# Attention and scan tree: value products at the end of the next step, root and reciprocal on folded sums

## The chip, the cores and the metric

One NeuronCore of a Trainium2 chip runs the whole model in one launch. The metric is the device time of the launch in microseconds, median of several runs; lower is better. TensorE is called PE in the profile, VectorE DVE, ScalarE ACT, GpSimd POOL and SyncE SP (its DMA queue SPq).

## What is computed

Six layers follow each other on x of 4 x 1024 x 128. Two of them matter here. The attention has 16 heads of 8 columns:

```python
q = rms_norm(proj(Wq), qn_w)
k = rms_norm(proj(Wk), kn_w)
v = proj(Wv)
scores = jnp.einsum('bhnd,bhmd->bhnm', q, k) * scale
attn = jax.nn.softmax(scores, axis=-1)
out = jnp.einsum('bhnm,bhmd->bhnd', attn, v)
return out.transpose(0, 2, 1, 3).reshape(B, N, D) @ Wo.T
```

The scan runs over the 1024 positions with a combine that normalises:

```python
def combine(left, right):
    z = left @ P1.T + right @ P2.T
    return z * jax.lax.rsqrt(jnp.mean(z * z, axis=-1, keepdims=True) + EPS)
h = jax.lax.associative_scan(combine, seq, axis=1)
```

The other four are mixture layers (routing, gathered rows, gated products); the change doesn't touch them.

## The kernel before

The program is a sequence of stages, each a block in which every engine runs its own list, with semaphores between them. There is no planner: the order on an engine is the order of the code.

**stage_attention** (L1151) works on 32 pairs of heads (4 batches x 8 pairs), each in 8 steps of 128 keys. In a step TensorE makes four by_key products (L1320), two heads by two halves of 512 queries, in the order ORDER = ((1, 0), (1, 1), (0, 0), (0, 1)); each goes to one of SLOTS = 3 PSUM slots of ps_p, and a product waits until the exponential three places back is done (s_e). ScalarE takes the exponential of each slot into pT (L1292). Beside each by_key product stands a by_query product (L1307), which works three steps ahead (LEAD) on the other row half of the array and fills ps_s, 1024 columns for each of two heads; VectorE reduces it to the negative maximum of each query (L1263). After the eighth step's maxima, GpSimd splits them in two bf16 parts (L1232, L1234), TensorE turns them (maxT, L1329, ahead of step MAX_AT = 6), ScalarE copies them (evac_max, L1273), and SP writes them as two more rows of QT (rows, L1203). The value products (values, L1341) take the pT of a step: four products of 9 columns, on four column strips of the array, summed over the eight steps in ps_o. They are issued in the middle of the next step, behind the second by_key product. evac_out (L1275) copies a finished ps_o to oT; it stands behind the exponentials of step 0 of the next pair; the first values of that pair wait for it (s_oe). SP stores oT in 8 transfers (L1195, L1197) behind the 12 loads of the pair three ahead (load_pair, L978, L979).

**stage_scan_tree** (L2044) runs 27 combines (scan_combines): up the tree 4 of 512 columns, 2 of 512, then 512, 256, 128 and so on to 4; down 4, 12, 28, 60, 124, 252, 508, 2 of 510 and 4 of 512. Each combine has a z product of two accumulated parts (L2096, L2097), a square on ScalarE (L2112), a sum over the partitions by a product with ones (L2102), which puts the same sum in every partition, a root (L2116), a reciprocal (L2134) and the product of z with it (L2136). Root, reciprocal and product are all on [128, columns]. A combine waits for those it reads (need). The function pipeline issues z of the next combine ahead of the sum of this one where the next doesn't need it. GpSimd copies columns of one level to the next (L2127). SP has no work in this block. The stage behind it multiplies by Wc, with four 128x128 products a chunk (L2196).

Of the kernel before, what the change touches and what calls it, by code (L numbers as in the profile page):

```python
# [1150 lines left out]
def stage_attention(nc, sems, K, A):  # L1151
# [4 lines left out]
    with st:  # L1156
# [110 lines left out]
        def _(act):  # L1267
# [15 lines left out]
            for i in range(PAIRS):  # L1283
                for s in range(PT_):
                    if s == MAX_AT and i + 1 < PAIRS:
                        evac_max(i + 1)
                    if PT_ * i + s >= 2:
                        act.wait_ge(s_pv, PT_ * i + s - 1)
                    for n in range(4):
                        k = turn(i, s, n)  # L1290
                        act.wait_ge(s_p, k + 1)
                        nc.scalar.activation(pT[:, (s % 2) * 4 + n, :], ps_p[:, k % SLOTS, :], ACT.Exp,  # L1292
                                             scale=SCALE).then_inc(s_e, 1)
                    if s == 0 and i:
                        evac_out(i - 1)
# [3 lines left out]
        def _(pe):  # L1299
# [54 lines left out]
            for i in range(PAIRS):  # L1354
                for s in range(PT_):
# [3 lines left out]
                    for h in range(2):  # L1359
                        for half in range(2):  # L1360
                            by_key(i, s, 2 * h + half)
                            if j < PAIRS:
                                by_query(j, t, h, half)
                        if h == 0 and (i or s):
                            values(*((i, s - 1) if s else (i - 1, PT_ - 1)))
# [678 lines left out]
def stage_scan_tree(nc, sems, K, Q):  # L2044
# [4 lines left out]
    with st:  # L2049
        m = Pool_(nc, st, sems, "sc")  # L2050
        sq = m.sb("sq", [P, RING, CW])
        eps = m.sb("eps", [P, 1])
        ps_z = m.ps("ps_z", [P, RING, CW])
        ps_m = m.ps("ps_m", [P, RING, CW])
# [5 lines left out]
        s_rc = m.sem("s_rc")  # L2060
        s_o = m.sem("s_o")
        s_cp = m.sem("s_cp")
        block = st.enter_context(nc.Block())
        combines, copies = scan_combines()

# [4 lines left out]
        def flat(t, g):  # L2070
            _, per, n = combines[g][:3]
            return t[:, g % RING, 0:per * n].rearrange("p (b n) -> p b n", n=n)

        def cols(t, g):
            _, per, n = combines[g][:3]
            return t[:, g % RING, 0:per * n]

        def pipeline(first, second):

            for g, (*_, need, _) in enumerate(combines):  # L2080
                if g and need == g:
                    second(g - 1)
                first(g)
                if g and need < g:
                    second(g - 1)
            second(len(combines) - 1)

        @block.tensor
        def _(pe):
# [10 lines left out]
            def sums(g):  # L2100
                pe.wait_ge(s_sq, g + 1)
                nc.tensor.matmul(cols(ps_m, g), K["ones"][:, :], cols(sq, g), start=True, stop=True  # L2102
                                 ).then_inc(s_m, 1)
            pipeline(z, sums)

        @block.scalar
        def _(act):
            act.wait_ge(s_eps, 1)
# [5 lines left out]
            def roots(g):  # L2114
                act.wait_ge(s_m, g + 1)
                nc.scalar.activation(cols(sq, g), cols(ps_m, g), ACT.Sqrt, bias=eps[:, 0:1],  # L2116
                                     scale=1.0 / D).then_inc(s_rt, 1)
            pipeline(squares, roots)
# [11 lines left out]
        def _(dve):  # L2130
            nc.vector.memset(eps[:, :], SCAN_EPS).then_inc(s_eps, 1)
            for g, (b, per, n, _, _, dst, _, _) in enumerate(combines):
                dve.wait_ge(s_rt, g + 1)
                nc.vector.reciprocal(cols(sq, g), cols(sq, g)).then_inc(s_rc, 1)  # L2134
                dve.wait_ge(s_rc, g + 1)
                nc.vector.tensor_tensor(out=view(dst, b, per, n), in0=flat(ps_z, g), in1=flat(sq, g),  # L2136
                                        op=ALU.mult).then_inc(s_o, 1)

# [62 lines left out]
def stage_scan(nc, sems, W, K, XY):  # L2201
    st = ExitStack()
    with st:
# [4 lines left out]
        stage_scan_tree(nc, sems, K, Q)  # L2208
# [84 lines left out]
def host_arrays(i):  # L2293
# [22 lines left out]
    a["wpt"] = c(a["wp"].transpose(0, 2, 1))  # L2316
    a["wc"] = c(np.asarray(i["L1_attn_Wc"]).T)
# [26 lines left out]
```

## Time and profile before

| | |
|---|---|
| median of 3 runs | 1826.41 us (1825.33 to 1830.8) |
| profiled execution | 1841.09 us, its span 1839.4 us |
| TensorE | 1359.4 us busy, 74% of the span |
| VectorE | 1194.8 us, 65% |
| ScalarE | 825.1 us, 45% |
| GpSimd | 292.3 us, 16% |
| attention, its 256 steps | about 361 to 1051 us of the span |
| scan tree | 1526 to 1672 us |

The share of busy time is an average over stages with different bounds. The attention and the tree are to be read each by itself: first which engines rest and behind what, then the timeline of one step or one combine, in which each start is followed back to the end that allowed it. In a timeline row the first number is the start, the second the time that the row covers (several instructions where it says x4), and the bracket holds the idle time of the engine before it and who ended it. A product of f32 operands shows as two records each. The strip of the page cuts the span in 40 slices of 46 us.

### The profile page before, as it was taken

To read this page: it belongs to the slowest core of one execution; us is meant where nothing else is said; L and a number is where in the kernel's file an instruction comes from. 1 tells how busy PE (TensorE), PEld (TensorE's weight loads), DVE (VectorE), ACT (ScalarE), POOL (GpSimd) and SP (SyncE) were. 2 spreads that over 40 slices of the span, in tenths; PEclk is the share of its full clock that TensorE was granted. 3 is DMA by queue.
4 is the path that set the end of the run, shared out by engine and by line. 5 is a ranking of instruction groups with operands and counts; after the bars stand their busy time and mean duration, and the time that the engine had idled before them with its cause. 6 is when DMAs were issued, how large, how long until landed. Compare 5 with 4: busy or idle time off the path is not lost. (4 is left out here: it accounts for less than half of the span.)

```text
span 1839.4 us, 25816 instructions
## 1 busy us (share of the span) xinstructions
PE 1359.4 (74%) x8200; PEld 647.7 (35%) x8201; DVE 1194.8 (65%) x2145; ACT 825.1 (45%) x1693; POOL 292.3 (16%) x432
## 2 busy tenths in 40 slices
PE   4769866788888888888888757999871666555456
PEld 4446534111111111111111045666561452323425
DVE  5424367788888888888888064344468456238753
ACT  3122235288888888888888513222340121111202
POOL 0611333121022002200000003311601200000030
PEclk9989878599999999999999666999975788566578
DMA  7111111111111221111210034111100000000001
GB/s 260 40 41 51 36 45 19 15 21 23 22 22 24 25 25 23 23 22 23 25 25 6 4 100 136 35 46 43 47 3 9 2 4 0 0 0 1 1 9 47
DMA packets 47020, 59.98 MB, mean 33 GB/s; under 512 B 14560, under 2 KB 33632, under 8 KB 45760
## 3 DMA queue, kind: packets, MB, share of 16 engines
q1 hardware_dynamic: 41088, 45.49, 11.9%
q0 software_dynamic: 5824, 13.12, 2.4%
q8 instruction: 60, 0.98, 0.2%
q14 instruction: 48, 0.39, 0.1%
HBM read 26.32 MB, written 16.25 MB: 23 GB/s over the span
## 5 line engine op out<-in xcount | busy, mean ns | idle before, releaser
L1263 DVE TENSOR_REDUCE at_negm<-at_ps_s 128x1 f32<-128x1024 f32 x512 | 606.0, 1220 | 74.0 <-PE at_ps_s L1307 70.2
L1292 ACT ACTIVATE at_pT<-at_ps_p 128x512 f32<-128x512 f32 x1024 | 535.9, 603 | 140.7 <-PE at_ps_p L1320 140.7
L1320 PE MATMUL at_ps_p<-a_QT,a_KT 50*128 50x512 bf16 x1024 | 319.0, 390 | 53.2 <-ACT at_pT L1292 27.9
L1307 PE MATMUL at_ps_s<-a_KT,a_QT 48*128 48x512 bf16 x1024 | 342.4, 396 | 5.6 <-DVE at_negm L1263 3.0
L1341 PE MATMUL at_ps_o<-at_pT,a_vx 128*9 128x512 f32 x2048 | 275.7, 611 | 39.4 <-ACT at_oT L1280 21.0
L1320 PEld LDWEIGHTS at_ps_p<-a_QT,a_KT 50*128 50x128 bf16 x1024 | 75.7, 94 | 392.1 <-ACT at_pT L1292 365.1
L1232 POOL TENSOR_TENSOR at_mp<-at_negm,g_zero 128x16 bf16<-128x16 f32 x32 | 6.9, 215 | 628.0 <-DVE at_negm L1263 462.1
L2134 DVE RECIPROCAL sc_sq<-sc_sq 128x512 f32<-128x512 f32 (+14 forms) x27 | 55.0, 2036 | 77.6 <-ACT sc_sq L2116 77.6
L1307 PEld LDWEIGHTS at_ps_s<-a_KT,a_QT 48*128 48x128 bf16 x1024 | 75.5, 94 | 66.6 <-DVE at_negm L1263 49.2
L1341 PEld LDWEIGHTS at_ps_o<-at_pT,a_vx 128*9 128x9 f32 x2048 | 31.6, 89 | 114.4 <-ACT at_pT L1292 107.4
L2096 PE MATMUL sc_ps_z<-s_E,g_XY 128*128 128x512 f32 (+14 forms) x54 | 31.3, 670 | 51.9 <-DVE s_E L2136 49.7
L822 DVE TENSOR_TENSOR fbx_gu<-fbx_ps_b,fbx_sg 128x352 f32<-128x352 f32 x36 | 18.9, 525 | 60.4 <-ACT fbx_sg L798 60.4
L822 DVE TENSOR_TENSOR fax_gu<-fax_ps_b,fax_sg 128x352 f32<-128x352 f32 x36 | 18.9, 525 | 60.3 <-ACT fax_sg L798 60.3
L1804 ACT ACT_TABLE_LOAD x2 | 2.6, 1283 | 120.0 <-PEq L1619 120.0
L2112 ACT ACTIVATE sc_sq<-sc_ps_z 128x512 f32<-128x512 f32 (+14 forms) x27 | 11.4, 422 | 96.6 <-PE sc_ps_z L2097 96.6
L571 POOL DMA_INDIRECT Hs<-fb_H,fb_slot x32 | 30.9, 967 | 124.8 <-SPq L539 115.4
L571 POOL DMA_INDIRECT Hs<-fa_H,fa_slot x32 | 31.5, 985 | 64.2 <-SPq L539 54.7
L798 ACT ACTIVATE fbx_sg<-fbx_ps_a 128x352 f32<-128x352 f32 x36 | 16.7, 463 | 50.6 <-PE fbx_ps_b L864 50.6
L798 ACT ACTIVATE fax_sg<-fax_ps_a 128x352 f32<-128x352 f32 x36 | 16.7, 463 | 50.4 <-PE fax_ps_b L864 50.4
L2127 POOL COPY s_E<-s_E 128x4 f32<-128x4 f32 (+9 forms) x10 | 5.5, 553 | 212.1 <-DVE s_E L2136 211.9
L864 PE MATMUL fax_ps_a<-g_w,fax_hsT 128*128 x72 | 31.8, 525 | 6.3 <-ACT fax_hsT L791 3.8
L864 PE MATMUL fbx_ps_a<-g_w,fbx_hsT 128*128 x72 | 31.9, 526 | 6.2 <-ACT fbx_hsT L791 3.9
(487 smaller groups left out, 2322.7 us busy)
## 6 DMA issues: line engine op xcount, KB each, us to landing
g_xwgu<-xwgu SPq DMA_DIRECT2D x4, 1536.0 KB, 18.2
a_QT<-a_parts SPq DMA_DIRECT2D x64, 48.0 KB
a_KT<-a_parts SPq DMA_DIRECT2D x64, 48.0 KB
g_xwd<-xwd SPq DMA_DIRECT2D x4, 768.0 KB, 20.8
g_w<-w SPq DMA_DIRECT2D x2, 1408.0 KB, 7.5
Hs<-far_zb SPq DMA_DIRECT2D x4, 640.0 KB, 14.4
Ys<-far_zb SPq DMA_DIRECT2D x4, 640.0 KB, 18.2
fax_hs<-Hs SPq DMA_DIRECT2D x18, 128.0 KB
```

What stands on the lines that cost most here:

```text
L571: nc.gpsimd.indirect_dma_start(out=F["Hs"][:, :], out_offset=at, in_=H[:, t, :], in_offset=None).then_inc(s_sc, 16)
L798: nc.scalar.activation(sg[:, w, :], ps_a[:, w, 0:I], ACT.Silu).then_inc(s_s, 1)
L822: nc.vector.tensor_tensor(out=gu[:, w, 0:I], in0=ps_b[:, w, 0:I], in1=sg[:, w, :], op=ALU.mult).then_inc(s_gu, 1)
L864: last = nc.tensor.matmul(ps[:, w, 0:I], hsT[:, w, :], wx[:, ds(e, 1), :].rearrange("p o i -> p (o i)"), start=True, stop=True)
L1263: nc.vector.tensor_reduce(out=negm[:, u, at:at + 1], in_=ps_s[:, h, :], axis=AX.X, op=ALU.max, negate=True).then_inc(s_mx, 1)
L1292: nc.scalar.activation(pT[:, (s % 2) * 4 + n, :], ps_p[:, k % SLOTS, :], ACT.Exp, scale=SCALE).then_inc(s_e, 1)
L1307: mm = nc.tensor.matmul(ps_s[:, h, half * CW:(half + 1) * CW], QT[r, i % RING, t * P:(t + 1) * P], KT[r, i % RING, half * CW:(half + 1) * ...
L1320: nc.tensor.matmul(ps_p[:, k % SLOTS, :], KT[r, i % RING, s * P:(s + 1) * P], QT[r, i % RING, half * CW:(half + 1) * CW], start=True, stop ...
L1341: last = nc.tensor.matmul(ps_o[g:g + DH + 1, :], vx[:, b * H + 2 * hp + h, s, :], pT[:, (s % 2) * 4 + n, :], start=(s == 0), stop=(s == PT ...
L2096: nc.tensor.matmul(flat(ps_z, g), Y[:, 0, :], view(left, b, per, n), start=True, stop=False)
L2112: nc.scalar.activation(cols(sq, g), cols(ps_z, g), ACT.Square).then_inc(s_sq, 1)
L2134: nc.vector.reciprocal(cols(sq, g), cols(sq, g)).then_inc(s_rc, 1)
```

## The change

In the attention, the values of step s-1 are issued behind all four by_key and by_query products of step s instead of behind the second, and the copy of ps_o moves from behind step 0 of the next pair to behind the second exponential of its step 1.

In the tree, each combine of 256 columns or more is called wide (15 of 27). Its sum is made as four products of a quarter of the columns each, with 32 columns of ones, onto four groups of 32 partitions of ps_m. Root and reciprocal then run on [128, columns / 4]. Four products with selection matrices (selq, 256 KB, loaded in this stage) spread the four quarters over all partitions in ps_b, ScalarE copies that to SBUF (rb), and the last product reads it from there. The other combines keep their work. The function scan_pipeline issues z at once, sums one combine behind, and spread two combines behind; where a combine needs earlier ones, all their steps are issued first, one combine after the other. ps_m shrinks from four buffers to two, is set to 1.0 at the start by VectorE, and a sum waits for the root two combines back; ps_b has two buffers.

```diff
--- before.py
+++ after.py
@@ -1291,8 +1291,8 @@
                         act.wait_ge(s_p, k + 1)
                         nc.scalar.activation(pT[:, (s % 2) * 4 + n, :], ps_p[:, k % SLOTS, :], ACT.Exp,
                                              scale=SCALE).then_inc(s_e, 1)
-                    if s == 0 and i:
-                        evac_out(i - 1)
+                        if s == 1 and n == 1 and i:
+                            evac_out(i - 1)
             evac_out(PAIRS - 1)
 
         @block.tensor
@@ -1356,13 +1356,12 @@
                     j, t = (i + 1, s + LEAD) if s + LEAD < PT_ else (i + 2, s + LEAD - PT_)
                     if s == MAX_AT and i + 1 < PAIRS:
                         maxT(i + 1)
-                    for h in range(2):
-                        for half in range(2):
-                            by_key(i, s, 2 * h + half)
-                            if j < PAIRS:
-                                by_query(j, t, h, half)
-                        if h == 0 and (i or s):
-                            values(*((i, s - 1) if s else (i - 1, PT_ - 1)))
+                    for n in range(4):
+                        by_key(i, s, n)
+                        if j < PAIRS:
+                            by_query(j, t, n // 2, n % 2)
+                    if i or s:
+                        values(*((i, s - 1) if s else (i - 1, PT_ - 1)))
             values(PAIRS - 1, PT_ - 1)
 
 
@@ -2041,7 +2040,31 @@
     return combines, copies
 
 
-def stage_scan_tree(nc, sems, K, Q):
+WIDE = 256
+
+
+def scan_pipeline(combines, *steps):
+
+    done = [0] * len(steps)
+
+    def advance(k, upto):
+        while done[k] < upto:
+            steps[k][1](done[k])
+            done[k] += 1
+
+    def finish(upto):
+        for c in range(upto):
+            for k in range(len(steps)):
+                advance(k, c + 1)
+
+    for g, (*_, need, _) in enumerate(combines):
+        finish(need)
+        for k, (lag, _) in enumerate(steps):
+            advance(k, g + 1 - lag)
+    finish(len(combines))
+
+
+def stage_scan_tree(nc, sems, K, W, Q):
 
     E_, Y = Q["E"], Q["Y"]
     RING = 4
@@ -2049,41 +2072,53 @@
     with st:
         m = Pool_(nc, st, sems, "sc")
         sq = m.sb("sq", [P, RING, CW])
+        rb = m.sb("rb", [P, 2, CW])
+        selq = m.sb("selq", [P, 4, P])
         eps = m.sb("eps", [P, 1])
         ps_z = m.ps("ps_z", [P, RING, CW])
-        ps_m = m.ps("ps_m", [P, RING, CW])
+        ps_m = m.ps("ps_m", [P, 2, CW])
+        ps_b = m.ps("ps_b", [P, 2, CW])
...
         block = st.enter_context(nc.Block())
         combines, copies = scan_combines()
+        wide = [g for g, (_, per, n, *_) in enumerate(combines) if per * n >= WIDE]
 
         def view(x, b, per, n):
             level, first, step = x
             return E_[level][:, b:b + per, first:first + step * (n - 1) + 1:step]
 
-        def flat(t, g):
+        def flat(t, g, ring=RING):
             _, per, n = combines[g][:3]
-            return t[:, g % RING, 0:per * n].rearrange("p (b n) -> p b n", n=n)
-
-        def cols(t, g):
+            return t[:, g % ring, 0:per * n].rearrange("p (b n) -> p b n", n=n)
+
+        def cols(t, g, ring=RING):
             _, per, n = combines[g][:3]
-            return t[:, g % RING, 0:per * n]
-
-        def pipeline(first, second):
-
-            for g, (*_, need, _) in enumerate(combines):
-                if g and need == g:
-                    second(g - 1)
-                first(g)
-                if g and need < g:
-                    second(g - 1)
-            second(len(combines) - 1)
+            return t[:, g % ring, 0:per * n]
+
+        def quarters(g):
+
+            _, per, n = combines[g][:3]
+            w = -(-per * n // 4)
+            return [(j, j * w, min(w, per * n - j * w)) for j in range(4)]
+
+        def narrow(t, g, ring=RING):
+
+            return t[:, g % ring, 0:quarters(g)[0][2]]
+
+        @block.sync
+        def _(sp):
+            sp.dma_start(selq[:, :, :], W["selq"]).then_inc(s_w, 16)
+            sp.wait_ge(s_w, 16)
 
         @block.tensor
         def _(pe):
@@ -2099,13 +2134,35 @@
 
             def sums(g):
                 pe.wait_ge(s_sq, g + 1)
-                nc.tensor.matmul(cols(ps_m, g), K["ones"][:, :], cols(sq, g), start=True, stop=True
-                                 ).then_inc(s_m, 1)
-            pipeline(z, sums)
+                if g >= 2:
+                    pe.wait_ge(s_rt, g - 1)
+                if g in wide:
+                    for j, at, n in quarters(g):
+                        last = nc.tensor.matmul(ps_m[32 * j:32 * j + 32, g % 2, 0:n], K["ones"][:, 0:32],
+                                                sq[:, g % RING, at:at + n], start=True, stop=True)
+                else:
+                    last = nc.tensor.matmul(cols(ps_m, g, 2), K["ones"][:, :], cols(sq, g), start=True, stop=True)
+                last.then_inc(s_m, 1)
+
+            def spread(g):
+                if g not in wide:
+                    return
+                k = wide.index(g)
+                if k == 0:
+                    pe.wait_ge(s_w, 16)
+                pe.wait_ge(s_rc, g + 1)
+                if k >= 2:
+                    pe.wait_ge(s_bc, k - 1)
+                for j, at, n in quarters(g):
+                    last = nc.tensor.matmul(ps_b[:, k % 2, at:at + n], selq[:, j, :], sq[:, g % RING, 0:n],
+                                            start=True, stop=True)
+                last.then_inc(s_b, 1)
+
+            scan_pipeline(combines, (0, z), (1, sums), (2, spread))
 
         @block.scalar
         def _(act):
-            act.wait_ge(s_eps, 1)
+            act.wait_ge(s_eps, 2)
 
             def squares(g):
                 act.wait_ge(s_z, g + 1)
@@ -2113,9 +2170,19 @@
 
             def roots(g):
                 act.wait_ge(s_m, g + 1)
-                nc.scalar.activation(cols(sq, g), cols(ps_m, g), ACT.Sqrt, bias=eps[:, 0:1],
-                                     scale=1.0 / D).then_inc(s_rt, 1)
-            pipeline(squares, roots)
+                of, to = (narrow(ps_m, g, 2), narrow(sq, g)) if g in wide else (cols(ps_m, g, 2), cols(sq, g))
+                nc.scalar.activation(to, of, ACT.Sqrt, bias=eps[:, 0:1], scale=1.0 / D).then_inc(s_rt, 1)
+
+            def copies_back(g):
+                if g not in wide:
+                    return
+                k = wide.index(g)
+                act.wait_ge(s_b, k + 1)
+                if k >= 2:
+                    act.wait_ge(s_o, wide[k - 2] + 1)
+                _, per, n = combines[g][:3]
+                nc.scalar.activation(rb[:, k % 2, 0:per * n], ps_b[:, k % 2, 0:per * n], ACT.Copy).then_inc(s_bc, 1)
+            scan_pipeline(combines, (0, squares), (1, roots), (2, copies_back))
 
         @block.gpsimd
         def _(pool):
@@ -2129,12 +2196,25 @@
         @block.vector
         def _(dve):
             nc.vector.memset(eps[:, :], SCAN_EPS).then_inc(s_eps, 1)
-            for g, (b, per, n, _, _, dst, _, _) in enumerate(combines):
+            nc.vector.memset(ps_m[:, :, :], 1.0).then_inc(s_eps, 1)
+
+            def turned(g):
                 dve.wait_ge(s_rt, g + 1)
-                nc.vector.reciprocal(cols(sq, g), cols(sq, g)).then_inc(s_rc, 1)
-                dve.wait_ge(s_rc, g + 1)
-                nc.vector.tensor_tensor(out=view(dst, b, per, n), in0=flat(ps_z, g), in1=flat(sq, g),
+                r = narrow(sq, g) if g in wide else cols(sq, g)
+                nc.vector.reciprocal(r, r).then_inc(s_rc, 1)
+
+            def scaled(g):
+                b, per, n, _, _, dst, _, _ = combines[g]
+                if g in wide:
+                    k = wide.index(g)
+                    dve.wait_ge(s_bc, k + 1)
+                    r = rb[:, k % 2, 0:per * n].rearrange("p (b n) -> p b n", n=n)
+                else:
+                    dve.wait_ge(s_rc, g + 1)
+                    r = flat(sq, g)
+                nc.vector.tensor_tensor(out=view(dst, b, per, n), in0=flat(ps_z, g), in1=r,
                                         op=ALU.mult).then_inc(s_o, 1)
+            scan_pipeline(combines, (1, turned), (2, scaled))
 
 
 def stage_scan_out(nc, sems, W, K, Q):
@@ -2314,6 +2394,9 @@
     a["identity"] = c(np.asarray(i["L1_attn_identity"]).reshape(P, 1))
     a["wp"] = c(np.stack([np.asarray(i["L1_attn_Wp1"]), np.asarray(i["L1_attn_Wp2"])]))
     a["wpt"] = c(a["wp"].transpose(0, 2, 1))
+    a["selq"] = np.zeros((P, 4, P), np.float32)
+    for j in range(4):
+        a["selq"][32 * j, j, :] = 1.0
     a["wc"] = c(np.asarray(i["L1_attn_Wc"]).T)
 
     a["steps"] = np.tile(np.concatenate([np.arange(SLOT_TILES), P * np.arange(TILES)]).astype(np.float32), (P, 1))
```

## Rows read from the trace of the kernel before

**Rows 1.** The page's strip of the granted clock; a window (busy by engine, clock).

```profile
PEclk9989878599999999999999666999975788566578
...
1030.00:1040.00 10.00, 9.29 (x35) 1.06 (x36) 0.00 (x0) 5.72 (x12) 0.00 (x0) 0.50 0.01 2
```

**Rows 2.** The page's group of VectorE's reductions (busy, mean ns, idle before).

```profile
L1263 DVE TENSOR_REDUCE at_negm<-at_ps_s 128x1 f32<-128x1024 f32 x512 | 606.0, 1220 | 74.0 <-PE at_ps_s L1307 70.2
```

**Rows 3.** Timeline of an ordinary attention step.

```profile
708.57 0.39 PE L1320 MATMUL at_ps_p<-a_QT,a_KT 50*128 50x512 bf16 x1
...
708.79 0.38 PE L1320 MATMUL at_ps_p<-a_QT,a_KT 50*128 50x512 bf16 x1
...
708.99 2.06 ACT L1292 ACTIVATE at_pT<-at_ps_p 128x512 f32<-128x512 f32 x4 [0.47 <-PE at_ps_p L1320]
...
709.24 2.36 DVE L1263 TENSOR_REDUCE at_negm<-at_ps_s 128x1 f32<-128x1024 f32 x2 [0.18 <-PE at_ps_s L1307]
...
709.64 0.39 PE L1320 MATMUL at_ps_p<-a_QT,a_KT 50*128 50x512 bf16 x1
...
710.13 1.05 PE L1341 MATMUL at_ps_o<-at_pT,a_vx 128*9 128x512 f32 x8
```

**Rows 4.** Timeline, step with the output's copy; an SP load.

```profile
703.93 0.67 SPq L978 DMA_DIRECT2D a_QT<-a_parts  x1
...
704.30 0.60 ACT L1280 ACTIVATE at_oT<-at_ps_o 128x512 f32<-128x512 f32 x1
...
705.05 1.05 PE L1341 MATMUL at_ps_o<-at_pT,a_vx 128*9 128x512 f32 x8 [0.68 <-ACT at_oT L1280]
```

**Rows 5.** Timeline, step with the transposed maxima.

```profile
716.19 0.39 PE L1320 MATMUL at_ps_p<-a_QT,a_KT 50*128 50x512 bf16 x1
...
717.75 0.39 PE L1320 MATMUL at_ps_p<-a_QT,a_KT 50*128 50x512 bf16 x1
...
718.07 1.05 PE L1341 MATMUL at_ps_o<-at_pT,a_vx 128*9 128x512 f32 x8
...
719.05 0.39 PE L1320 MATMUL at_ps_p<-a_QT,a_KT 50*128 50x512 bf16 x1
```

**Rows 6.** Timeline, ScalarE in the last pair.

```profile
1040.50 2.06 ACT L1292 ACTIVATE at_pT<-at_ps_p 128x512 f32<-128x512 f32 x4 [1.60 <-PE at_ps_p L1320]
```

**Rows 7.** Timeline, the seventh combine of the tree (512 columns).

```profile
1564.30 2.07 PE L2096 MATMUL sc_ps_z<-s_E,g_XY 128*128 128x512 f32 x2 [7.65 <-DVE s_E L2136]
...
1568.77 2.08 PE L2102 MATMUL sc_ps_m<-sc_sq,g_ones 128*128 128x512 f32 x2 [0.69 <-ACT sc_sq L2112]
1570.88 0.69 ACT L2116 ACTIVATE sc_sq<-sc_ps_m,sc_eps 128x512 f32<-128x512 f32 x1 [2.16 <-PE sc_ps_m L2102]
1571.60 3.35 DVE L2134 RECIPROCAL sc_sq<-sc_sq 128x512 f32<-128x512 f32 x1 [7.35 <-ACT sc_sq L2116]
```

**Rows 8.** Timeline, a combine of 128 columns: sum, root, reciprocal.

```profile
1583.90 0.79 PE L2102 MATMUL sc_ps_m<-sc_sq,g_ones 128*128 128x128 f32 x2 [0.37 <-ACT sc_sq L2112]
1584.73 0.37 ACT L2116 ACTIVATE sc_sq<-sc_ps_m,sc_eps 128x128 f32<-128x128 f32 x1 [0.88 <-PE sc_ps_m L2102]
1585.13 0.95 DVE L2134 RECIPROCAL sc_sq<-sc_sq 128x128 f32<-128x128 f32 x1 [2.88 <-ACT sc_sq L2116]
```

**Rows 9.** Timeline, four 128x128 products behind the tree.

```profile
1683.03 2.04 PE L2196 MATMUL so_ps_y<-so_w,so_pr 128*128 128x128 f32 x8 [1.24 <-DVE so_pr L2171]
```

**Rows 10.** Timeline: first z products, first of the tail, last product.

```profile
1525.99 1.14 PE L2096 MATMUL sc_ps_z<-s_E,g_XY 128*128 128x512 f32 x2 [1.05 <-PEq L1945]
...
1527.86 1.06 PE L2096 MATMUL sc_ps_z<-s_E,g_XY 128*128 128x512 f32 x2
...
1633.85 2.07 PE L2096 MATMUL sc_ps_z<-s_E,g_XY 128*128 128x510 f32 x2 [4.86 <-DVE s_E L2136]
...
1671.12 0.69 DVE L2136 TENSOR_TENSOR s_E<-sc_ps_z,sc_sq 128x512 f32<-128x512 f32 x1
```

**Rows 11.** Transfers, a load of 256 KB (KB each, us to landing).

```profile
mad_hc<-mae_H SPq DMA_DIRECT2D x1, 256.0 KB, 2.6
```

More of the change, by code:

```diff
@@ L2051, in stage_scan_tree @@
         sq = m.sb("sq", [P, RING, CW])
+        rb = m.sb("rb", [P, 2, CW])
+        selq = m.sb("selq", [P, 4, P])
         eps = m.sb("eps", [P, 1])
         ps_z = m.ps("ps_z", [P, RING, CW])
-        ps_m = m.ps("ps_m", [P, RING, CW])
+        ps_m = m.ps("ps_m", [P, 2, CW])
+        ps_b = m.ps("ps_b", [P, 2, CW])
+        s_w = m.sem("s_w")
         s_eps = m.sem("s_eps")
@@ L2060, in stage_scan_tree @@
         s_rc = m.sem("s_rc")
+        s_b = m.sem("s_b")
+        s_bc = m.sem("s_bc")
         s_o = m.sem("s_o")
@@ L2207, in stage_scan @@
         stage_scan_in(nc, sems, W, K, Q)
-        stage_scan_tree(nc, sems, K, Q)
+        stage_scan_tree(nc, sems, K, W, Q)
         stage_scan_out(nc, sems, W, K, Q)
```

## Prediction

> **What bounds the kernel now.** The strip of the granted clock [rows 1] is read first, because it shows the two stretches that the change touches. The attention runs from 364 to 1051 us: its slices stand at 9 and more of ten, 2.4 GHz, until its last part, where the window of 1030 to 1040 shows 0.50, 1.2 GHz [rows 1]. The scan tree runs from 1526 to 1672 us, in slices of 5, 6 and 8.
>
> In the attention the group of VectorE's reductions comes next [rows 2]: 606 us of work and 74 us idle, so that VectorE looks like the bound, with TensorE as what it waits for. The timeline of an ordinary step says why [rows 3]. I call the by_key product K, the by_query product Q, the value products V and the exponential E. Before, TensorE's order in a step is K0 Q, K1 Q, V of the step before, K2 Q, K3 Q. The cycle reads so: E of K2 starts at 708.99, four E take 2.06 (so one starts 0.49 after the other), the second ends and V starts at 710.13, 1.14 after 708.99; the next K2 starts 0.98 after V (718.07 to 719.05 [rows 5]); E follows its K by 0.42 (708.57 to 708.99). Sum 1.14 + 0.98 + 0.42 = 2.54 us, the period: VectorE too shows 2.36 of work and 0.18 of rest. ScalarE rests 0.47 of it [rows 3]. So the bound is not an engine but this loop: V waits for the last E of the step before, and K2, with the next E behind it, waits for V.
>
> In the tree every combine of 512 columns is a chain. The seventh [rows 7]: z and square from 1564.30 to the sum at 1568.77 (4.47), sum to root 2.11, root to reciprocal 0.72, reciprocal 3.35 and 0.04 to the product, product 0.69 [rows 10] and 0.05 to the next z: 11.43 us. Where several combines are independent, the reciprocal and the product (3.35 + 0.69, less an overlap) hold VectorE and set the pace, 4.0 a combine.
>
> **Attention, part by part.** Nothing is removed; V moves from behind K1 to behind K3, and the copy of ps_o to oT from behind E3 of step 0 to behind E1 of step 1.
>
> The ordinary step. V of step s-1 now starts behind K3 of step s, when its E are long done, so the old wait goes. What is late next: K3 needs the slot that E0 frees, and K0 of the next step stands behind V. E0 start to its freed slot and K3: 0.65 (708.99 to 709.64, the same wait at K1 before) [rows 3]. K3 to V: in the step with the transposed maxima K1 starts at 717.75 and V at 718.07, with V's own waits long met: 0.32 [rows 5]. V to K0: 0.98 [rows 5]. K0 to E0: 0.42, 0.43 with the hand-over [rows 3]. Sum 0.65 + 0.32 + 0.98 + 0.43 = 2.38 us. Below it lie ScalarE's own four E, 4 x 0.49 = 1.95, and VectorE's floor, two reductions in 2.36 with no gap [rows 3]. VectorE must not starve: a reduction starts 0.67 behind the first of the two K with which its two Q go (708.57, 708.79, reduction at 709.24 [rows 3]), so the next reduction can start 0.06 (hand-over, an estimate) + 0.22 + 0.32 + 0.98 + 0.67 = 2.25 us after the end of a reduction of the other half; VectorE itself comes to it after about 2.33, its two reductions in between. It holds, by 0.08. The step goes from 2.54 to 2.38, bounds 2.36 (the VectorE floor) and 2.54.
>
> The step with the evacuation. Before: two E (0.97), the copy at 704.30 to V at 705.05 (0.75) [rows 4], V to K 0.98, K to E 0.42: 3.12. After: E0 and E1 of step 1 (0.97), the copy and V(i, 0), which waits for it, 0.75, V to K0 0.98, E 0.42: 3.12 again. Behind that V on TensorE now stand K0 and Q of step 2, before K2 and Q; the wait holds ScalarE and VectorE as before. No gain, no loss.
>
> The step with the maxima. Before 2.86, from K2 to K2 (716.19 to 719.05 [rows 5]). After, the transpose stands between V and K0 of step 6; it adds its own passage to 2.38, between a quarter of a K's 0.39 and the 0.32 of a switch; I take 0.17, so 2.55. Gain 0.31.
>
> Queues. SP issues 12 loads, 8 stores and 2 row copies a pair. The stores wait for the copy, which comes some 1.4 us later, but SP first issues the 12 loads, one in about 0.7 [rows 4], so over 8 us, and the copy is done by then: hidden. The row copies come behind both, 14 us into a pair of 20, and are wanted at its end. GpSimd's splits are done a step before they are needed. A pair: 6 x 0.16 + 0 + 0.31 = 1.27 us. The last pair has no Q and runs at 1.2 GHz, with 2.06 of E and 1.60 of waiting a step [rows 6], 3.66; there V passes slowly enough to stand on the loop in either place, and I take no gain. 31 x 1.27 = 39, say 40 us, bounds 0 and 46 (the VectorE floor adds 0.02 a step).
>
> The Trainium skill (TensorEngine Tiling (Array Packing), Key Properties) says that changing the tiling mode drains TensorE, and each V sits between products of another mode. The trace agrees that a switch costs, 0.32 instead of 0.22, and shows no more than that. A full drain of the K ahead is a rival below.
>
> **Tree, part by part.** 27 combines, of which 15 have 256 or more columns (8 on the way up, 7 down). For each wide one at 512 columns:
> - Sums: one product of 512 columns becomes four of 128 on four strips of 32 columns of the array. V shows four such (eight rows) side by side in 1.05 at 2.4 GHz [rows 3], as much as the two rows of one 512-column product take (1.06 [rows 10]); a 128-column sum goes 0.83 from start to root at 1.2 GHz [rows 8], I take 0.9 (0.6 at 2.4 GHz, an estimate) for 2.11.
> - Root: 0.72 becomes 0.40; reciprocal 3.39 becomes 0.99 (both [rows 8]).
> - Added: the spread, four products 128x128 with four weights, 2.04 at 1.2 GHz for the same shape in the next stage [rows 9] and half of that, 1.1 with the fixed part, at 2.4; 0.05 for the hand-over; and a ScalarE copy of 512 columns, 0.60 like the one in [rows 4] and 0.05.
>
> Chain of a lone one at 1.2 GHz: 4.47 + 0.9 + 0.40 + 0.99 + 2.1 + 0.65 + 0.74 = 10.25 against 11.43, a gain of 1.2; if the clock rises in midst of it, sum and spread both halve (1.1 and 1.0 less), and the gain is 1.0 or so; for the one on the way down (508 columns) I take 0.9. For 256 columns an estimate halves these parts: root, sum and reciprocal then save some 1.9, the spread (weights, not columns, set most of it) and the copy add some 2.3, a loss of 0.4.
>
> Where they overlap, the pace passes from VectorE (4.0 each) to TensorE: z 1.87 [rows 10], sums 0.5, spread 1.1, so 3.5 at 2.4 GHz; twice that at 1.2. Up, the first six: I lay them out from z0 = 0 at 2.4 GHz in the code's order. z0 0, z1 1.9, sums0 3.8, z2 4.3, sums1 6.2, spread0 6.8, z3 7.9, sums2 9.8, spread1 10.4, copy and product to 12.9; z4 12.9, sums3 14.8, spread2 15.4; the code then finishes combine 3 first: spread3 17.0, its product at 19.6, z5 19.6; sums4 21.5, spread4 23.7, sums5 24.9, spread5 27.2, product at 29.7. The seventh z stood at 38.3 (1564.30 less 1525.99 [rows 7, 10]): 8.6 less. The last third has long gaps and may fall to 1.2 GHz, costing 2 to 4; I take 6. Down, the last six in the same way from z21 (1633.85): spread21 7.4, z23 9.9, z24 12.4, z25 17.4, z26 21.0, spread25 25.2, spread26 28.7, last product to 31.2, against 1671.12 + 0.69 - 1633.85 = 38.0 [rows 10]: 6.8 less, I take 5.5 for the same reason. All at 1.2 GHz there would be nothing to gain in either.
>
> Hidden: the memset of ps_m (some 1.2 us by the reduction of as many columns [rows 2]) ends before the first square at 2.1; the 256 KB of selq land in some 2.6 us, like a load of that size before [rows 11], and are wanted at 6.8; uncovered, they would cost once what is missing. Narrow combines keep their chain. Tree: 6 + 1.2 - 0.4 + 0.9 + 5.5 = 13.2, bounds 2 and 18.
>
> **Sum.** 40 + 13 = 53 us. The profiled execution took 1841.1 us, its span 1839.4; the median of the plain runs is 1826.4, 0.8% below. The saved waits are the same in both, so 1826.4 - 53 = 1773 us (profiled: span about 1786).
>
> **Rivals.**
> (A) K3 to V is a full drain, its 0.39 [rows 3] and 0.1 for the start of V (an estimate), in place of 0.32; the loop is 2.38 + 0.17 = 2.55, as now: the attention gains little or nothing, only the tree: 1826 - 13 = 1813, and between it and 1773 for part of it. For: V between products of another mode. Against: the 0.32 of [rows 5].
> (B) The tree stays at 1.2 GHz in its overlapped parts: it gains 2 to 5, together 1782. For: slices of 5 and 6 [rows 1]. Against: TensorE becomes its bound and has fewer gaps.
> (C) Slower. TensorE's granted clock falls in the attention: the clock follows what the array does, not only how busy it is: in the last pair, without Q, TensorE is busy 9.3 of 10 us and has 1.2 GHz [rows 1]; a new order of the same products could bring that about earlier. A step there takes 3.66 [rows 6] instead of 2.38, 1.28 more (with Q about as much). After 53 us of gain the kernel is even with 41 of 248 steps at 1.2 GHz and measurably slower from 46; with a quarter of the steps (62) it ends at 1773 + 79 = 1852. Against: 9 and more in all slices before, and the same products in less time.
> (D) The change moves V but the loop finds the same length by another wait, for instance ps_o's, and the tree's added copy and spread eat its gain: within 0.3%.
>
> **Chances.** Forecast 0.66 (its own range 1762 to 1788), A 0.12, B 0.12, C 0.07, D 0.03. A measurement of this kernel can tell about 0.3%, 5.5 us. Faster: forecast, B, and nearly all of A, 0.89; same 0.04; slower 0.07. The range must leave out no more than two in ten: from 1760 (attention at the VectorE floor and the tree at its best) to 1802, which holds the forecast, B, and A where it takes less than two thirds of the gain.
>
> **What would show it.** Ordinary step: period 2.38, V no longer waiting for E, K3 to V 0.32, VectorE's idle before the reductions from 74 us to about 30. Evacuation step 3.12. Attention over at about 1011. Tree: z6 32 us after z0, reciprocals of 0.95, four spread products in 1.1 to 2.0, tree about 133 long instead of 146. Wrong it is if K3 to V is above 0.4, if the reductions still wait in each step, or if the clock strip shows less than 9 in the attention.

## Result, and the profile after

The changed kernel takes 1779.4 us (median of 4 runs, 1775.2 to 1786.7), the kernel before beside it 1828.6 (4 runs, 1825.3 to 1836.9): ratio 0.973, 95% interval 0.968 to 0.978. The forecast was 1773. Faster as forecast, by 49 us and not by 53; the two halves of that sum missed in opposite directions.

The strip of the granted clock and the group of VectorE's reductions on the page of the changed kernel, for [rows 1] and [rows 2]:

```profile
PEclk9989888789999999999999966999985879566578
...
L1263 DVE TENSOR_REDUCE at_negm<-at_ps_s 128x1 f32<-128x1024 f32 x512 | 602.7, 1219 | 48.3 <-PE at_ps_s L1307 30.1
```

The clock stands at 9 in the attention as before: rival C did not come. VectorE's rest before the reductions fell from 74.0 to 48.3 us; I had written about 30.

An ordinary step of the changed kernel on the timeline, against [rows 3]:

```profile
714.17 0.39 PE L1320 MATMUL at_ps_p<-a_QT,a_KT 50*128 50x512 bf16 x1
...
714.65 2.06 ACT L1292 ACTIVATE at_pT<-at_ps_p 128x512 f32<-128x512 f32 x4 [0.37 <-PE at_ps_p L1320]
...
715.30 0.39 PE L1320 MATMUL at_ps_p<-a_QT,a_KT 50*128 50x512 bf16 x1
...
715.62 0.12 PEld L1341 LDWEIGHTS at_ps_o<-at_pT,a_vx 128*9 128x9 f32 x8 [0.23 <-issue]
...
716.60 0.39 PE L1320 MATMUL at_ps_p<-a_QT,a_KT 50*128 50x512 bf16 x1
```

K0, E0, K3, V, and the next K0. The weight load of V now names "issue" and not ScalarE: V waits for nothing. The period is 716.60 - 714.17 = 2.43 us. Its parts are 0.48 (K0 to E0), 0.65, 0.32 and 0.98; forecast were 0.43, 0.65, 0.32 and 0.98.

The step with the copy, for [rows 4], and K0 and E0 of the step with the maxima, for [rows 5]:

```profile
701.25 0.39 PE L1320 MATMUL at_ps_p<-a_QT,a_KT 50*128 50x512 bf16 x1
...
701.73 2.06 ACT L1292 ACTIVATE at_pT<-at_ps_p 128x512 f32<-128x512 f32 x4
...
709.03 1.08 ACT L1292 ACTIVATE at_pT<-at_ps_p 128x512 f32<-128x512 f32 x2 [0.37 <-PE at_ps_p L1320]
...
710.00 0.60 ACT L1280 ACTIVATE at_oT<-at_ps_o 128x512 f32<-128x512 f32 x1
...
710.75 1.05 PE L1341 MATMUL at_ps_o<-at_pT,a_vx 128*9 128x512 f32 x8 [0.68 <-ACT at_oT L1280]
711.73 0.39 PE L1320 MATMUL at_ps_p<-a_QT,a_KT 50*128 50x512 bf16 x1
...
712.22 1.08 ACT L1292 ACTIVATE at_pT<-at_ps_p 128x512 f32<-128x512 f32 x2 [0.63 <-PE at_ps_p L1320]
```

Copy step: E0 at 709.03, the next E0 at 712.22, so 3.19 by these rounded rows; the median of the copy steps is 3.18. Maxima step: K0 701.25 back to the K0 at 698.76 is 2.48. From one copy to the next a pair now takes 20.27 us (median), before 21.22.

Two windows of the last pair (busy by engine, clock), the first in the kernel before, the second in the changed one:

```profile
1030.00:1050.00 20.00, 18.02 (x67) 1.90 (x67) 0.00 (x0) 10.94 (x22) 0.00 (x0) 0.50 0.00 1
```

```profile
990.00:1010.00 20.00, 15.05 (x100) 3.25 (x96) 0.00 (x0) 16.81 (x34) 0.00 (x0) 1.00 0.03 5
```

From its predecessor's copy to its own the last pair took 28.20 us before, mostly at 1.2 GHz, and 17.60 after, at 2.4 GHz.

The tree, timeline: the first z product, the seventh combine whole, to the z behind it (for [rows 7]); the last product:

```profile
1484.86 1.14 PE L2131 MATMUL sc_ps_z<-s_E,g_XY 128*128 128x512 f32 x2 [1.05 <-PEq L1944]
...
1514.47 2.08 PE L2131 MATMUL sc_ps_z<-s_E,g_XY 128*128 128x512 f32 x2 [1.41 <-DVE s_E L2215]
...
1518.94 0.43 PE L2141 MATMUL sc_ps_m<-sc_sq,g_ones 128*32 128x128 f32 x8 [0.69 <-ACT sc_sq L2169]
1519.44 0.37 ACT L2174 ACTIVATE sc_sq<-sc_ps_m,sc_eps 128x128 f32<-128x128 f32 x1 [0.55 <-PE sc_ps_m L2141]
1519.84 0.95 DVE L2204 RECIPROCAL sc_sq<-sc_sq 128x128 f32<-128x128 f32 x1 [5.42 <-ACT sc_sq L2174]
1520.85 1.40 PE L2157 MATMUL sc_ps_b<-sc_sq,sc_selq 128*128 128x128 f32 x8 [1.47 <-DVE sc_sq L2204]
1522.28 0.60 ACT L2184 ACTIVATE sc_rb<-sc_ps_b 128x512 f32<-128x512 f32 x1 [2.48 <-PE sc_ps_b L2157]
1522.91 0.69 DVE L2215 TENSOR_TENSOR s_E<-sc_ps_z,sc_rb 128x512 f32<-128x512 f32 x1 [2.12 <-ACT sc_rb L2184]
1523.66 1.22 PE L2131 MATMUL sc_ps_z<-s_E,g_XY 128*128 128x256 f32 x2 [1.41 <-DVE s_E L2215]
...
1612.56 0.69 DVE L2215 TENSOR_TENSOR s_E<-sc_ps_z,sc_rb 128x512 f32<-128x512 f32 x1 [2.55 <-ACT sc_rb L2184]
```

The seventh z stands 29.6 us behind the first (before 38.3), its combine takes 1523.66 - 1514.47 = 9.19 (before 11.43), and the tree ends 1613.25 - 1484.86 = 128.4 us after it began (before 145.8).

The profiled spans differ by 61.2 us: 38.9 from the attention's first by_key product to its last copy, 17.4 in the tree, 4.9 spread over the rest. Of the 38.9, 28.3 are the thirty pairs ahead of the last and 10.6 the last pair.

### The profile page after: what moved, and what is told of

Read it like the earlier page. It is cut to its first block and busy times, and to the rows that moved or that the text cites. A ratio compares the mean times of both kernels' runs of the same rounds, so it can differ in the third digit from the quotient of the medians.

```text
span 1778.2 us, 26302 instructions
## 1 busy us (share of the span) xinstructions
PE 1354.3 (76%) x8406; PEld 663.6 (37%) x8411; DVE 1158.3 (65%) x2146; ACT 831.2 (47%) x1708; POOL 291.8 (16%) x432
## 5 line engine op out<-in xcount | busy, mean ns | idle before, releaser
L1263 DVE TENSOR_REDUCE at_negm<-at_ps_s 128x1 f32<-128x1024 f32 x512 | 602.7, 1219 | 48.3 <-PE at_ps_s L1307 30.1
L1307 PE MATMUL at_ps_s<-a_KT,a_QT 48*128 48x512 bf16 x1024 | 354.6, 396 | 5.8 <-DVE at_negm L1263 3.2
L1320 PE MATMUL at_ps_p<-a_QT,a_KT 50*128 50x512 bf16 x1024 | 309.7, 384 | 38.1 <-ACT at_pT L1292 15.6
L1341 PE MATMUL at_ps_o<-at_pT,a_vx 128*9 128x512 f32 x2048 | 268.7, 596 | 21.1 <-ACT at_oT L1280 21.0
L2204 DVE RECIPROCAL sc_sq<-sc_sq 128x128 f32<-128x128 f32 (+11 forms) x27 | 20.3, 751 | 74.3 <-ACT sc_sq L2174 74.3
```

What stands on the lines that cost most here:

```text
L1263: nc.vector.tensor_reduce(out=negm[:, u, at:at + 1], in_=ps_s[:, h, :], axis=AX.X, op=ALU.max, negate=True).then_inc(s_mx, 1)
L1307: mm = nc.tensor.matmul(ps_s[:, h, half * CW:(half + 1) * CW], QT[r, i % RING, t * P:(t + 1) * P], KT[r, i % RING, half * CW:(half + 1) * ...
L1320: nc.tensor.matmul(ps_p[:, k % SLOTS, :], KT[r, i % RING, s * P:(s + 1) * P], QT[r, i % RING, half * CW:(half + 1) * CW], start=True, stop ...
L1341: last = nc.tensor.matmul(ps_o[g:g + DH + 1, :], vx[:, b * H + 2 * hp + h, s, :], pT[:, (s % 2) * 4 + n, :], start=(s == 0), stop=(s == PT ...
L2204: nc.vector.reciprocal(r, r).then_inc(s_rc, 1)
```

## Experiments

**The kernel before, once more.** Nothing is edited. The profiled last pair of before ran at 1.2 GHz; was that the kernel, or that execution?

> The kernel before, profiled a second time. In the first profile the last pair of the attention ran at 1.2 GHz (copy of the output to copy of the output 28.2 us, steps of 3.66) and that execution took 1841 us where the plain runs take 1825 to 1837. Theory (the clock of the last pair differs from run to run): the 30 full pairs again 21.23 us each, the last pair either 28 or, with the clock kept at 2.4 GHz, 8 x 2.54 less the head start, about 18 us, and the whole time follows it by 10 us. Rival (the old order always loses the clock in the last pair, the new one always keeps it): again 28 us, and the change's gain holds these 10 us in every run.

It took 1823.1 us. The window that covers most of its last pair:

```profile
1020.00:1035.00 15.00, 11.81 (x71) 1.93 (x71) 0.00 (x0) 12.16 (x24) 0.00 (x0) 1.00 0.03 5
```

Same program, full clock, and a last pair of 19.64 us instead of 28.20. So the clock there changes from one execution to the next, and at equal clock the change saves 19.64 - 17.60 = 2.0 us in it. The attention's gain is 28.3 + 2.0 = 30.3 us; with the tree's 17.4 that is 48, beside the 49 of the medians.

**Each half alone.** First the attention's edit with the old tree, then the tree's edit with the old attention, each shown in part and against the changed kernel:

```diff
 # attention alone: stage_scan_tree as before
-def stage_scan_tree(nc, sems, K, W, Q):
+def stage_scan_tree(nc, sems, K, Q):
 ...
 # tree alone: V behind K1 again, the copy behind E3 of step 0
-                    if i or s:
-                        values(*((i, s - 1) if s else (i - 1, PT_ - 1)))
+                        if h == 0 and (i or s):
+                            values(*((i, s - 1) if s else (i - 1, PT_ - 1)))
```

> Only the attention's part of the change on the kernel before. Theory (loop E0, K3, V, K0 of 2.43 us and a step with the copy of 3.18): pairs of 20.27 us, so 30 x 0.96 = 29 us less, plus 10 us where the last pair had been at 1.2 GHz: ratio 0.979 to 0.984, tree 146 us as before. Rival (the two parts depend on each other, the tree's own gain needs the attention's later start or its clock): the tree changes too.

> Only the tree's part on the kernel before. Theory (TensorE becomes the pace of the overlapped combines and keeps 2.4 GHz there): tree 128 to 130 us in place of 146, 17 us less, ratio 0.990 to 0.991; first z to seventh z 29.6 us, tail 31.5. Rival (part of it comes from the clock's phase, which the attention's end sets): between 8 and 17 us less, the tree 129 to 138 us, ratio 0.991 to 0.995.

Attention alone: 1797.4 us, ratio 0.984 (0.982 to 0.985), pairs of 20.27, the tree 145.5 long. Tree alone: 1810.5, ratio 0.992 (0.990 to 0.994), pairs of 21.22, the tree 128.4. Against 1826.7 that is 29.3 and 16.2 us. Each half has the pairs and the tree length that it has in the changed kernel, within 0.1 us: the halves are independent.

**The new order of the tree without the narrow sums.** WIDE = 4096 leaves no combine wide. What stays new is `scan_pipeline`'s order and what came with it: the ring of two for the sums with its wait, the memset, the load of selq.

```diff
-WIDE = 256
+WIDE = 4096
```

> The changed kernel with no combine wide: the new order of the tree's steps (scan_pipeline, ring of two for the sums) with root, reciprocal and product on all columns as before. Theory (the new order alone costs, since VectorE now takes the reciprocal of the next combine, 3.35, ahead of the product of this one; the whole gain is that of the folded reciprocal): tree 149 to 153 us in place of 146. Rival (the order brings part of the gain): tree 135 to 145 us.

1809.2 us (one execution), the tree 150.3 long. The order, with what came with it, costs 4.5 us; the reciprocals are back at 3.3 each:

```profile
1492.67 6.56 DVE L2204 RECIPROCAL sc_sq<-sc_sq 128x512 f32<-128x512 f32 x2 [4.25 <-ACT sc_sq L2174]
```

So the sums, roots and reciprocals on a quarter of the columns, with spread and copy paid, bring 150.3 - 128.4 = 21.9.

**The copy one E earlier.** ps_o's copy stands behind E0 and not E1 of step 1.

```diff
-                        if s == 1 and n == 1 and i:
+                        if s == 1 and n == 0 and i:
```

> The changed kernel, with the copy of the output (ps_o to oT) one exponential earlier: behind E0 of step 1 of the next pair in place of E1. Theory (V of the new pair waits for that copy, and K0 of the next step with the next E0 stands behind V): the step goes from 3.18 to 2.7 us (V at copy start + 0.75, K0 0.98 later, E0 0.48 later, copy 0.49 behind E0), 0.48 x 31 = 15 us less than the changed kernel, ratio to before 0.964. Rival (ScalarE's own order is what costs there, the copy delays E1 to E3 by as much): step 3.1 to 3.2, no gain, ratio as the changed kernel, 0.973.

1765.3 us, ratio 0.966 (0.965 to 0.968); pairs of 19.78. Its copy step on the timeline:

```profile
698.80 0.60 ACT L1292 ACTIVATE at_pT<-at_ps_p 128x512 f32<-128x512 f32 x1 [0.37 <-PE at_ps_p L1320]
699.29 0.59 ACT L1280 ACTIVATE at_oT<-at_ps_o 128x512 f32<-128x512 f32 x1
...
700.03 1.05 PE L1341 MATMUL at_ps_o<-at_pT,a_vx 128*9 128x512 f32 x8 [0.19 <-ACT at_oT L1280]
701.01 0.39 PE L1320 MATMUL at_ps_p<-a_QT,a_KT 50*128 50x512 bf16 x1
```

One E of 0.49 less lies between K0 and V, and V still waits for the copy. The copy was on the loop, as the forecast had it, and one E of it need not have been.

**The 0.05 us between K0 and E0, three times.** The only term of the step's sum that missed is 0.48 where I took 0.43. First idea: E0 waits for V two steps back, and that has moved later. A third set of pT buffers lets it wait for V three steps back:

```diff
-        pT = m.sb("pT", [P, 8, CW])
+        pT = m.sb("pT", [P, 12, CW])
 ...
-                    if PT_ * i + s >= 2:
-                        act.wait_ge(s_pv, PT_ * i + s - 1)
+                    if PT_ * i + s >= 3:
+                        act.wait_ge(s_pv, PT_ * i + s - 2)
 ...
-                        nc.scalar.activation(pT[:, (s % 2) * 4 + n, :], ps_p[:, k % SLOTS, :], ACT.Exp,
+                        nc.scalar.activation(pT[:, (PT_ * i + s) % 3 * 4 + n, :], ps_p[:, k % SLOTS, :], ACT.Exp,
 ...
```

> The changed kernel with room in pT for three steps of exponentials in place of two, so that E0 of a step waits for the value products three steps back and not for those just ahead of K0. Theory (the 0.05 by which the step missed 2.38, E0 0.48 behind K0 and not 0.43, is that wait: V's end and ScalarE's start behind it): E0 0.42 to 0.43 behind K0, step 2.38, pair 19.9, 11 us less than the changed kernel. Rival (a product right behind V ends later than its row says, whoever waits for it): E0 stays 0.48 behind K0, step 2.43, pair 20.27, no change.

1780.8 us, pairs of 20.27, E0 still 0.48 behind K0. The idea fell: that wait is not late. Second idea: the half of the array's rows. The heads change places in the loads, the rows of the maxima and both score products; one of the four places:

```diff
-                r = slice(h * HR, h * HR + KM)
+                r = slice((1 - h) * HR, (1 - h) * HR + KM)
```

> The changed kernel with the two heads' places exchanged in the loads, the scores' and the values' operands: K0, the first score product that E of the step frees, now works on rows 0 to 49 of the array and not on rows 64 to 113. Nothing else moves. Theory 1: the 0.05 us that the way from K0 to E took more than forecast (0.48 against the 0.43 from K2 to E of the kernel before, where K2 worked on rows 0 to 49) hangs on the half of the rows; then E starts 0.42 to 0.44 us behind K0, an ordinary step falls from 2.43 to 2.38 us, a pair from 20.27 to about 19.9 and the time from 1779 to about 1769 us. Theory 2: it hangs on the place, K0 standing first behind a value product; then it stays at 0.48, 20.27 and 1779 us.

Pairs of 20.27, E0 0.48 behind K0 (713.76, 714.24): it fell too. (Median 1785.2 us, 1784.2 to 1789.8; the last pair ran partly at 1.2 GHz in its profiled execution, 25.65 us.) The swap together with the early copy:

> The changed kernel with the copy of the finished sums behind E of the first head of the second step (as in the run with the early copy, 19.78 us a pair) and with the heads' places exchanged between the halves of the rows. Theory 1 (the half of the rows): 0.05 us less in each of about seven steps, a pair of 19.4 us, about 1754 us. Theory 2 (the place behind a value product): as the early copy alone, 19.78 us a pair and 1765 us.

1763.9 us, ratio 0.967 (0.965 to 0.968), pairs of 19.78: the early copy's own figures, so nothing from the rows. Third idea: the wait is never late, but E0 carries it as a second wait. In TensorE's list V of two steps back stands ahead of K0, so the wait for K0 covers it:

```diff
-                    if PT_ * i + s >= 2:
-                        act.wait_ge(s_pv, PT_ * i + s - 1)
```

> The changed kernel without ScalarE's wait for the value products two steps back. The first E of a step carries two waits there, one for those value products and one for K0; the second is enough, since K0 stands behind them on TensorE. In the kernel before, the E that closed the loop was the third of its step, which carries one wait only. Theory 1: the second wait costs the 0.05 us that the way from K0 to E0 took more than forecast, however long it has been met; then E0 starts 0.43 us behind K0, an ordinary step takes 2.38 us, a pair about 19.9 us, and the time falls by about 12 us from 1779 to 1767. Theory 2: the 0.05 us has another cause; then 0.48, 20.27 and 1779 us.

1765.5 us, ratio 0.963 (0.959 to 0.967), pairs of 19.79. An ordinary step of it, K0, E0, K3, V, K0:

```profile
693.80 0.39 PE L1318 MATMUL at_ps_p<-a_QT,a_KT 50*128 50x512 bf16 x1
...
694.23 2.06 ACT L1290 ACTIVATE at_pT<-at_ps_p 128x512 f32<-128x512 f32 x4 [0.31 <-PE at_ps_p L1318]
...
694.88 0.39 PE L1318 MATMUL at_ps_p<-a_QT,a_KT 50*128 50x512 bf16 x1
...
695.20 1.04 PE L1339 MATMUL at_ps_o<-at_pT,a_vx 128*9 128x512 f32 x8
...
696.18 0.39 PE L1318 MATMUL at_ps_p<-a_QT,a_KT 50*128 50x512 bf16 x1
```

The forecast step: 0.43 from K0 to E0, 2.38 in all. A second wait that had been met for long cost 0.06 us in each of eight steps, 0.48 a pair, 14 us in the kernel (1765.5 against 1779.4).

The trace of the changed kernel has the second wait as an instruction of its own, in ScalarE's sequencer, once for each of the 254 steps whose E0 carries two waits (duration 17 ns each):

```profile
L1291 ACTq EVENT_SEMAPHORE  x254: 17/17/17, 367.5 to 1008.4; - x127
```

It starts 0.42 behind K0, as an E with one wait does, and E0 starts 0.06 behind it. In the trace without the wait it is gone. It is this separate instruction that waits for K0, the late one, and E0 itself carries the wait long met; no run tried them the other way round, so whether the second wait would then be free stays open. Nor does a second wait cost everywhere: K0 of a pair's first step carries two as well, and V to K0 takes 0.98 there as in the other steps, since K0 stands behind V anyway.

**All of it together.** One wait at E0, the early copy, and V's own wait for E taken off (K3 ahead of it waits for a later E; it stays at the very last V):

```diff
-                pe.wait_ge(s_e, turn(i, s, 3) + 1)
+                if i == PAIRS - 1 and s == PT_ - 1:
+                    pe.wait_ge(s_e, turn(i, s, 3) + 1)
```

> The same with the copy of the finished sums behind E of the first product of the second step, and without the value products' wait for the last E of the step before (K3, which stands ahead of them, already waits for a later E; the wait stays at the very last value products). If both earlier readings hold, a pair is 19.78 - 0.4 = 19.4 us and the time about 1753 us; if the value products' wait too costs 0.05 us though long met, K3 to V falls from 0.32 to 0.27 and a pair to 19.0 us, 1741 us. If a met wait costs nothing, 19.78 and 1765 us.

1745.9 us (6 runs, 1742.4 to 1749.1), ratio 0.953 (0.949 to 0.956), the fastest of all, 33 us below the median of the change under study. K3 to V stays 0.32, so V's single met wait cost nothing there. Yet a pair is 19.21 and not 19.4. The rest is in the copy step, where V had two waits, one of them late:

```profile
690.37 0.59 ACT L1280 ACTIVATE at_oT<-at_ps_o 128x512 f32<-128x512 f32 x1
...
691.02 1.05 PE L1340 MATMUL at_ps_o<-at_pT,a_vx 128*9 128x512 f32 x8
```

Copy to V is 0.65, where it was 0.74 with two waits (699.29 to 700.03 above). Here too the second wait was an instruction of its own, on TensorE, 31 times, and is gone. VectorE's rest before the reductions is down to 16.8 us beside 602.7 of work, so VectorE is now next to being the bound.

**Third pT set, early copy and a 256-column combine left narrow** (the edits above, and WIDE = 257):

> The changed kernel with three things: the copy of the output behind E0 of step 1, pT for three steps, and the combine of 256 columns no longer wide. Theory: pair 6 x 2.38 + 2.65 + 2.43 = 19.4, 27 us less in the attention than the changed kernel, the lone combine of 256 columns 6.6 in place of 6.9; about 1752, ratio 0.959. Rival (E0's wait is not it): as with the earlier copy alone, 1765, ratio 0.966.

1766.3 us, ratio 0.965 (0.961 to 0.969), pairs of 19.78: the early copy did it all. The 256-column combine takes 6.58 instead of 6.91 us, too little to show in the time.

**V in one pass.** Exponentials and values in bf16 and not f32, which changes the precision of the result's sums. It tests whether V's passage of 0.98 is on the loop.

```diff
-        pT = m.sb("pT", [P, 8, CW])
+        pT = m.sb("pT", [P, 8, CW], BF16)
 ...
-                 "vx": ma.sb("vx", [P, B * H, PT_, DH + 1]), "OT": ma.sb("OT", [P, T]), "SS": ma.sb("SS", [P, CW]),
+                 "vx": ma.sb("vx", [P, B * H, PT_, DH + 1], BF16), "OT": ma.sb("OT", [P, T]), "SS": ma.sb("SS", [P, CW]),
```

> The changed kernel with the exponentials and the values in bf16 (vx and pT), so that a value product is one pass and not four; the sum over the keys is then less exact. Theory (V stands on the loop, next is VectorE's floor of two reductions, 2.36): V to K0 some 0.25, the loop would be 1.7, the step becomes 2.36 to 2.37 with VectorE without gaps, pair 19.0 to 19.2, some 35 us less than the changed kernel. Rival (ScalarE, or the 3 slots of ps_p, set the step however short V is): step 2.43 as now, pair 20.2.

1788.5 us (one execution), pairs of 20.51. The strip, 200 us of the attention as a window, and K0, E0, K3, V, K0 of a step:

```profile
PEclk9989887755555555555555566999975779566578
```

```profile
600.00:800.00 200.00, 196.81 (x948) 46.53 (x946) 183.39 (x157) 168.49 (x332) 24.69 (x52) 0.50 0.20 24
...
699.57 0.60 PE L1320 MATMUL at_ps_p<-a_QT,a_KT 50*128 50x512 bf16 x1
...
700.27 2.07 ACT L1292 ACTIVATE at_pT<-at_ps_p 128x512 bf16<-128x512 f32 x4 [0.52 <-PE at_ps_p L1320]
...
700.92 0.60 PE L1320 MATMUL at_ps_p<-a_QT,a_KT 50*128 50x512 bf16 x1
...
701.46 0.60 PE L1341 MATMUL at_ps_o<-at_pT,a_vx 128*9 128x512 bf16 x4
...
701.99 0.60 PE L1320 MATMUL at_ps_p<-a_QT,a_KT 50*128 50x512 bf16 x1
```

The loop is the same: 0.70 + 0.65 + 0.54 + 0.53 = 2.42 us. V to K0 fell by 0.45, from 0.98 to 0.53, so V is on the loop. But the array was granted 1.2 GHz for the whole attention, K took 0.60 instead of 0.39, and K0 to E0 and K3 to V together rose by 0.44 (from 0.48 and 0.32), which ate the gain; some steps are longer still, and the pair is 0.24 longer. The number 2.43 is the rival's, its reason is not. The profile shows TensorE busy in 98% of the window: in this run the busy share did not tell which clock it got. It is the only execution of any kernel here with a mean clock under 0.860 (0.688); that bf16 brought the clock down is likely, but one execution doesn't show it, and what in the products would decide was not tried further.

## Why the prediction was right or wrong

**The bound** was read rightly. With V behind K3 its wait is gone, the loop runs E0, K3, V, K0, and every cut on that loop came back in full: 0.49 for the copy's E, 0.48 for eight second waits.

**The ordinary step** was to take 2.38 and took 2.43. The failed term is K0 to E0, "0.42, 0.43 with the hand-over". I read it at an E that carries one wait and used it for E0, which carries two. The rows to see it were there: E to K with one wait is 0.65 [rows 3], copy to V with two is 0.75 [rows 4]. The forecast took both as they stood and didn't ask why they differ. The runs with one wait took 0.06 us less at E0 and 0.09 at V. The Trainium skill (Perfetto Trace Analysis, Identifying Dependency Chains) says that instructions which wait on multiple engines may get semaphore instructions put ahead of them. The trace agrees: 254 of them ahead of E0, none once the wait is gone.

**The copy step** was to stay 3.12 and took 3.18, the same 0.06. **The maxima step** was to take 2.55 and took 2.48: its K0 to E0 has the 0.48, but the transpose between V and K0 added some 0.05 where I took 0.17. In a pair: 6 x 0.11 - 0.06 + 0.38 = 0.98, measured 0.95, forecast 1.27. That is 10 us of the attention's miss.

**K3 to V** stayed 0.32 and not the 0.49 of rival A, which is out. The Trainium skill (TensorEngine Tiling (Array Packing), Key Properties) says that a change of the tiling mode drains TensorE; the trace shows no more than 0.1 over the 0.22 from one K to the next.

**The last pair.** "There V passes slowly enough to stand on the loop in either place, and I take no gain" took the clock of one execution for the kernel's. At equal clock it saved 2.0 us; by luck of the two profiled executions, 10.6. That is also why the spans differ by more than the medians.

**The tree** was to give 13.2 and gave 17.4. The first six and the last six were laid out at 29.7 and 31.2 us and took 29.6 and 31.5; I took off 2.6 and 1.3 for a falling clock. It was 0.96 in the first six (0.76 before) and 0.88 in the last six (0.77 before), so rival B is out. The seventh saved 2.24 and not 1.2, the 508-column one 0.38 and not 0.9. I had put both old and new parts at one clock, and they got different ones. The new sum of the seventh ran at full clock (a window), where the old one took 2.08 at 0.50:

```profile
1518.90:1519.50 0.60, 0.43 (x8) 0.16 (x8) 0.00 (x0) 0.06 (x1) 0.00 (x0) 1.00 0.00 0
```

In the 508-column one it is the other way round. The old sum took 1.12 at 1.00, the new sum and spread ran at 0.50:

```profile
1627.87 1.12 PE L2102 MATMUL sc_ps_m<-sc_sq,g_ones 128*128 128x508 f32 x2 [0.68 <-ACT sc_sq L2112]
```

```profile
1576.12 0.65 PE L2141 MATMUL sc_ps_m<-sc_sq,g_ones 128*32 128x127 f32 x8 [0.68 <-ACT sc_sq L2169]
1576.84 0.37 ACT L2174 ACTIVATE sc_sq<-sc_ps_m,sc_eps 128x127 f32<-128x127 f32 x1 [0.77 <-PE sc_ps_m L2141]
...
1578.24 2.08 PE L2157 MATMUL sc_ps_b<-sc_sq,sc_selq 128*128 128x127 f32 x8 [1.47 <-DVE sc_sq L2204]
```

So at 1.2 GHz the sum goes 0.72 from start to root where I estimated 0.9, and the spread 2.12 where I had 2.1; in the seventh they took 0.50 and 1.43, and that alone is 0.9 of its 2.24. The 256-column loss, 0.33 against 0.4, held.

**Sum.** 30 + 17 against 40 + 13: the errors of 10 and 4 us have opposite signs, and the total came closer than its parts deserve.

## What to carry to other kernels

Count the waits of the instruction that closes a loop, and take its start delay from a row with the same number. On such an instruction a wait that another already covers is worth taking away even when it has long been met. When a wait is removed, look at once for what else lies on the loop that forms (here the copy's second E), and after narrowing a data type for speed, look at whether the array keeps its clock. Price the old and the new form of a stage each at the clock that it will get: the same edit was worth 2.24 us in one combine of the tree and 0.38 in another.

## What the runs showed that was not expected

A long-met second wait cost 0.06 us at ScalarE's E0 and 0.09 at TensorE's V, each behind a late first one; it stands in the trace as an instruction of its own. A single met wait at V cost nothing (K3 to V 0.32 with and without it). TensorE can be busy 98% of 200 us and have 1.2 GHz, with less work per step than the same kernel at 2.4. The last pair of one and the same program took 28.20 us in one execution, mostly at 1.2 GHz, and 19.64 in another at 2.4. Whether the clock in that pair has a cause in the program stays open.
